# Four fused layers: label bias by TensorE in the graph layer, a folded projection and 64-key scores in the second layer, another order in the last

**Trace summary.** One profiled execution on the slowest core, in us unless ns is written; L12 is line 12 of the kernel. 1 busy time (PEld: TensorE's weight loads), 2 busy tenths in 40 slices (PEclk: granted clock), 3 DMA queues, 4 the chain that ended last, 5 costly groups with the idle time before them and its releaser, 6 DMA issues. The chain is left out here.

```text
span 3357.7 us, 49365 instructions
## 1 busy us (share of the span) xinstructions
PE 2875.2 (86%) x20152; PEld 2057.6 (61%) x20152; DVE 2014.4 (60%) x2444; ACT 1408.3 (42%) x2065; POOL 1341.3 (40%) x947
## 2 busy tenths in 40 slices
PE   4899999968999999978887886788888888888888
PEld 3566666657777777745554554465666666666666
DVE  5666777633455545368888887455555555555553
ACT  1233333324444444444555552444444444444443
POOL 1355455524443333322222223544444444444442
PEclk8899999979999999989999897799999999999999
DMA  5000000010000000010001000000000000000000
GB/s 199 10 0 0 0 0 0 0 47 1 1 0 0 0 0 0 1 58 23 23 23 34 23 23 26 1 7 7 7 7 7 7 7 11 10 7 7 7 7 13
DMA packets 17026, 50.98 MB, mean 15 GB/s; under 512 B 1489, under 2 KB 7505, under 8 KB 16593
## 3 DMA queue, kind: packets, MB, share of 16 engines
q1 hardware_dynamic: 16848, 48.45, 4.1%
HBM read 40.05 MB, written 8.39 MB: 14 GB/s over the span
## 5 line engine op out<-in xcount | busy, mean ns | idle before, releaser
L551 POOL TENSOR_TENSOR l_h_low<-l_h,l_h_high 128x512 fp32r<-128x512 f32 x256 | 374.9, 1472 | 342.5 <-ACT l_h_high L546 342.4
L1755 POOL TENSOR_TENSOR l_h_low<-l_h,l_h_high 128x512 fp32r<-128x512 f32 x128 | 178.3, 1393 | 434.1 <-ACT l_h_high L1699 434.1
L544 ACT ACTIVATE l_h<-l_psh,bias_columns 128x512 f32<-128x512 f32 x256 | 175.7, 686 | 324.2 <-PE l_psh L466 323.4
L1325 POOL TENSOR_TENSOR l_scores<-l_scores,l_sums 128x640 f32<-128x640 f32 x64 | 85.8, 1341 | 452.1 <-DVE l_sums L1416 452.1
L466 PE MATMUL l_psag<-l_m_high,l_fc_high 128*128 128x512 f32 x512 | 241.7, 472 | 0.5 <-DVE l_m_low L505 0.5
L466 PE MATMUL l_pso<-l_h_high,l_w_high 128*128 128x512 f32 x512 | 228.7, 447 | 0.0
L466 PE MATMUL l_psh<-l_m_high,l_w_high 128*128 128x512 f32 x512 | 210.2, 411 | 14.5 <-issue 8.1
L466 PE MATMUL l_psag<-l_m_high,l_fc_low 128*128 128x512 f32 x512 | 210.3, 411 | 0.0
L466 PE MATMUL l_pso<-l_h_low,l_w_high 128*128 128x512 f32 x512 | 203.5, 397 | 0.0
L466 PE MATMUL l_psh<-l_m_high,l_w_low 128*128 128x512 f32 x512 | 203.5, 397 | 0.0
L466 PE MATMUL l_pso<-l_h_high,l_w_low 128*128 128x512 f32 x512 | 203.1, 397 | 0.0
(11 more groups left out here) (317 smaller groups left out, 7301.9 us busy)
## 6 DMA issues: line engine op xcount, KB each, us to landing
l_adj<-in_adj SPq DMA_DIRECT2D x16, 880.0 KB, 4.6
x_all<-in_x SPq DMA_DIRECT2D x16, 512.0 KB, 3.6
out_x<-x_all SPq DMA_DIRECT2D x16, 512.0 KB, 2.6
weights_a<-in_L_cond_W SPq DMA_DIRECT2D x2, 1024.0 KB, 16.5
l_w<-in_L_cond_mlp_w SPq DMA_DIRECT2D x2, 1024.0 KB, 6.3
weights_a<-in_L_cond_w_fc SPq DMA_DIRECT2D x1, 2048.0 KB, 7.4
x_all<-in_L_cond_Wm SPq DMA_DIRECT2D x1, 1536.0 KB, 7.3
x_all<-in_L_cond_film_w SPq DMA_DIRECT2D x2, 512.0 KB, 9.2
```

Source lines behind the costliest of these rows:

```text
L544: self.nc.scalar.activation(self.h[:, b], self.ps_h[:, j % 2], self.func, bias=self.b1[:, j:j + 1]).then_inc(self.act.sem, 1)
L551: self.nc.gpsimd.tensor_tensor(self.h_low[:, b], self.h[:, b], self.h_high[:, b], ALU.subtract).then_inc(self.low.sem, 1)
L1325: nc.gpsimd.tensor_tensor(a, a, r, ALU.mult).then_inc(g_pn.sem, 1)
L1755: nc.gpsimd.tensor_tensor(hidden_low[:, j % 2], hidden[:, j % 2], hidden_high[:, j % 2], ALU.subtract).then_inc(f_low.sem, 1)
```

**Timings so far.**

| what | value |
|---|---|
| time, median of 3 | 3355.94 us (3353.7 to 3363.01) |
| profiled execution, its own time / span | 3359.46 us / 3357.7 us |
| busy of the span: PE, DVE, ACT, POOL | 86%, 60%, 42%, 40% |
| L1, 500 us in its middle (800 to 1300 us) | PE 484.15, DVE 249.20, ACT 240.24, POOL 196.21 us; clock 1.00 |
| L2, 300 us in its middle (1600 to 1900 us) | PE 240.37, DVE 267.20, ACT 156.54, POOL 76.56 us; clock 0.91 |
| L3, 1000 us in its middle (2200 to 3200 us) | PE 888.70, DVE 548.82, ACT 424.45, POOL 456.15 us; clock 0.95 |

**Computes.**

```python
# L1
Q = h @ q_w + q_b; K = h @ k_w + k_b; V = h @ v_w + v_b
scores = jnp.einsum('bnd,bmd->bnm', Q, K) * D ** (-0.5)      # 64 x 64 per sequence
out = jnp.einsum('bnm,bmd->bnd', softmax(scores), V)
x = x_in + (out @ proj_w + proj_b)
# L2, for both directions
aff = jnp.einsum('bnhd,bmhd->bnhm', qh, kh) * (1.0 / np.sqrt(dh))   # m < 20
mask = cond_adj[:, :, None, :] > 0
aff = jnp.where(mask, aff, NEG) + label_bias[:, :, None, :]         # NEG = -9e15
w = softmax(aff)
```

**Patch.** In L1 the value weight is multiplied by the projection weight once, before the first group, so the values come out projected; the value bias goes through the projection into one bias. The step "proj" and the copy of the attention ahead of it are gone. Scores are computed for each sequence alone (64 keys), two sequences stacked on the partitions; the mask is gone, and the scale moves into the exponential.

In L2 the label bias, with -9e15 where the mask hides a key, is split into a rounded high part and the rest, and TensorE adds both to the bank of scores by products with a unit matrix. VectorE reads the maximum straight from the bank. ScalarE now adds the output bias ("biased"). Each engine's order in the slots is a list of its own.

In L0 and L3 only the lists of the order change; that of L3 changes much.

```diff
             def scores(pe, n, w):                                   # L1
-                for p in range(NP):
-                    c = slice(p * P, (p + 1) * P)
-                    for k in range(KT):
-                        last = nc.tensor.matmul(ps_a[:, c], q[:, k, c], k_[:, k, c], start=(k == 0), stop=(k == KT - 1))
+                for c in range(2):
+                    for b in range(2):
+                        for k in range(KT):
+                            for h in range(2):
+                                tok, at = ((2 * c + h) * 2 + b) * S, (2 * c + b) * S
+                                last = nc.tensor.matmul(ps_a[h * S:(h + 1) * S, at:at + S], q[:, k, tok:tok + S], k_[:, k, tok:tok + S],
+                                                        start=(k == 0), stop=(k == KT - 1))
...
             def attend(pe, n, w):                                   # L1
-                for p in range(NP):
-                    for t in range(KT):
-                        last = nc.tensor.matmul(ps_f[:, t, p * P:(p + 1) * P], vt[:, p, t * P:(t + 1) * P], pt[:, p], start=True, stop=True)
+                for t in range(KT):
+                    for p in range(NP):
+                        for b in range(2):
+                            rows, at, h = slice(b * S, (b + 1) * S), (t * NP + p) * S, p % 2
+                            last = nc.tensor.matmul(ps_f[:, b, at:at + S], vt[rows, p, t * P:(t + 1) * P], pt[rows, p // 2, h * S:(h + 1) * S],
+                                                    start=True, stop=True)
-            def out_project(pe, n, w):
-                pe.wait_ge(s_o.sem, s_o.after(n))
+            def fold_projection(pe):
                 for t in range(KT):
-                    last = product(ps_f[:, t], K["l1_wo"], h_in[:, w], t)
-                last.then_inc(s_pm.sem, 1)
+                    for k in range(KT):
+                        last = nc.tensor.matmul(ps_h[:, 0, t * D:(t + 1) * D], K["l1_wvT"][:, k, t * P:(t + 1) * P], K["l1_wo"][:, k], start=(k == 0), stop=(k == KT - 1))
...
             def scores(pe, n, p, u):                                # L2
-                g_a0.wait(pe, n, p - 1)
+                pe.wait_ge(g_llow.sem, g_llow.after(n))
+                g_sub.wait(pe, n, p - 1)
+                for r in range(2):
+                    for part in (lbias_high, lbias_low):
+                        both = part[:, u, p].rearrange("p (d m) -> p d m", m=NGT).unsqueeze(1).broadcast_to([P, H // 2, DIRS, NGT])
+                        nc.tensor.matmul(by_head(r)[..., 0:NGT], unit[:], both, start=(part is lbias_high), stop=False)
...
             def softmax_a(v, n, p, u):                              # L2
-                nc.vector.tensor_tensor(a, by_head(ps_s[:]), spread(keep), ALU.mult).then_inc(g_a0.sem, 1)
-                nc.vector.tensor_tensor(a, a, spread(lbias), ALU.add).then_inc(g_a1.sem, 1)
-                nc.vector.reduce_max(mx[:, p % 2], flat, AX.X).then_inc(g_mx.sem, 1)
+                nc.vector.reduce_max(mx[:, p % 2], scores, AX.X).then_inc(g_mx.sem, 1)
...
-    ("norm1.square", dict(act=12)), ("norm1.sum", dict(pool=12)), ("exp3", dict(act=13)),
+    act={0: "qk2", 3: "qk3", 7: "exp0", 8: "norm1.square", 9: "exp1 t0", 11: "pv0", 12: "exp2 t1", 13: "pv1 exp3", 14: "t2", 16: "pv2", 17: "t3 pv3",
+        19: "norm2.square", 23: "m_high qk0 qk1"},
+    pool={0: "perm0", 2: "perm1", 4: "perm2 perm3", 5: "kb0 kb1", 7: "kb2", 9: "sum0", 10: "kb3 sum1", 12: "norm1.sum sum2", 13: "norm1.invert",
+        14: "sum3", 18: "norm2.sum", 22: "norm2.invert"},
```

More of the change, by code:

```diff
@@ L584, in tensor_end, with three_stage @@
         return end
-def three_stage(engine, who, table, steps, part, parts, end=None, unrolled=False):
-    after = [[name for name, at in table if at.get(who) == g] for g in range(parts)]
-    early = {name for name, at in table if at.get("ahead") == 2}
+def three_stage(engine, who, order, steps, part, parts, end=None, unrolled=False):
+    after = [order[who].get(g, "").split() for g in range(parts)]
+    early = set(order["early"].split())
     assert sum(map(len, after)) == len(steps), (who, sorted(steps), after)
@@ L619, in three_stage @@
     body(NG - 1, None, None, 1)
[L623 to L642, removed]
+L0_ORDER = dict(
+    pe={4: "c norm1.mean", 8: "norm1.variance norm2.mean", 10: "norm1.spread", 11: "norm2.variance", 14: "norm2.spread", 15: "b"},
+    act={4: "norm1.square", 8: "norm2.square", 14: "m_high"},
+    pool={4: "norm1.sum", 6: "norm1.invert", 8: "norm2.sum", 9: "norm2.invert", 15: "turn_in scan"},
+    dve={0: "norm1.sum", 2: "norm1.center", 4: "skip norm2.sum", 6: "norm1.guard", 8: "norm2.center norm1.apply", 10: "norm2.guard", 12: "norm2.apply",
+        13: "m_low", 15: "turn_in scan"},
+    early="b turn_in scan")
@@ new lines @@
+L1_ORDER = dict(
+    pe={0: "scores v", 5: "transposes", 7: "norm1.variance attend", 9: "norm1.spread", 12: "norm2.variance", 14: "norm2.spread", 15: "qk"},
+    act={0: "exp v", 3: "norm1.square", 5: "transposes", 9: "norm2.square", 12: "in_high", 14: "m_high", 15: "k"},
+    pool={3: "norm1.sum", 5: "norm1.invert", 9: "norm2.sum", 11: "norm2.invert"},
+    dve={0: "softmax_a", 1: "softmax_b", 5: "norm1.guard", 6: "attend", 9: "norm1.apply", 11: "norm2.guard", 12: "in_low",
+        13: "norm2.apply", 14: "q m_low"},
+    early="in_high in_low q qk k")
@@ L914, in transposes @@
                 pe.wait_ge(s_pn.sem, s_pn.after(n))
-                for p in range(NP):
-                    last = nc.tensor.transpose(ps_a[:, p * P:(p + 1) * P], sc[:, p], K["ident"])
+                for c in range(2):
+                    last = nc.tensor.transpose(ps_a[:, c * P:(c + 1) * P], sc[:, 2 * c:2 * c + 2].rearrange("p a m -> p (a m)"), K["ident"])
                 last.then_inc(s_tm.sem, 1)
@@ L921, in attend @@
                 pe.wait_ge(s_v.sem, s_v.after(n))
-                for p in range(NP):
-                    for t in range(KT):
-                        last = nc.tensor.matmul(ps_f[:, t, p * P:(p + 1) * P], vt[:, p, t * P:(t + 1) * P], pt[:, p], start=True, stop=True)
+                for t in range(KT):
[4 more added lines that the diff above has]
+                                                    start=True, stop=True)
                 last.then_inc(s_om.sem, 1)
-            def out_project(pe, n, w):
-                pe.wait_ge(s_o.sem, s_o.after(n))
+            def fold_projection(pe):
                 for t in range(KT):
-                    last = product(ps_f[:, t], K["l1_wo"], h_in[:, w], t)
-                last.then_inc(s_pm.sem, 1)
-            steps = {"qk": queries_keys, "v": values, "scores": scores, "transposes": transposes, "attend": attend, "proj": out_project,
+                    for k in range(KT):
+                        last = nc.tensor.matmul(ps_h[:, 0, t * D:(t + 1) * D], K["l1_wvT"][:, k, t * P:(t + 1) * P], K["l1_wo"][:, k], start=(k == 0), stop=(k == KT - 1))
+                last.then_inc(fold_mm.sem, 1)
+                b0 = V["L1_cond_v_b"]
+                for t in range(KT):
+                    for k in range(KT):
+                        last = nc.tensor.matmul(ps_h[:, 1, t:t + 1], K["l1_wo"][:, k, t * P:(t + 1) * P], bias[:, b0 + k:b0 + k + 1], start=(k == 0), stop=(k == KT - 1))
+                last.then_inc(fold_mm.sem, 1)
+            fold_projection(pe)
+            steps = {"qk": queries_keys, "v": values, "scores": scores, "transposes": transposes, "attend": attend,
                      **n1.steps("pe", "norm1"), **n2.steps("pe", "norm2")}
-            three_stage(pe, "pe", L1_TABLE, steps, ff.part("pe", pe), 2 * HJ, ff.tensor_end(pe))
+            three_stage(pe, "pe", L1_ORDER, steps, ff.part("pe", pe), 2 * HJ, ff.tensor_end(pe))
         @block.scalar
@@ L1017, in softmax_b @@
                 v.wait_ge(s_rr.sem, s_rr.after(n))
-                nc.vector.tensor_tensor(sc[:], sc[:], rs[:].unsqueeze(2).broadcast_to([P, NP, P]), ALU.mult).then_inc(s_pn.sem, 1)
+                nc.vector.tensor_tensor(sc[:], sc[:], rs[:].unsqueeze(2).broadcast_to([P, NP, S]), ALU.mult).then_inc(s_pn.sem, 1)
             def attended(v, n, w):
                 v.wait_ge(s_om.sem, s_om.after(n))
-                b0 = V["L1_cond_v_b"]
+                s_ffo.wait(v, n, -2)
+                by_batch = lambda a: a.rearrange("p (a b s) -> p b a s", b=2, s=S)
                 for t in range(KT):
[L1025 to L1033, removed]
+                    for b in range(2):
+                        a = ps_f[:, b, t * NP * S:(t + 1) * NP * S].rearrange("p (a s) -> p a s", s=S)
+                        last = nc.vector.scalar_tensor_tensor(by_batch(x1[:, w, t])[:, b], a, proj_bias[:, t:t + 1], by_batch(x_all[:, n, t])[:, b], ALU.add, ALU.add)
                 last.then_inc(s_x1.sem, 1)
@@ L1045, in in_low @@
                 nc.vector.tensor_tensor(h_low[:, w], h_in[:, w], h_high[:], ALU.subtract).then_inc(g_low.sem, 1)
```

(114 more changed lines are left out.)

139 lines of the change are left out of this document (58 added, 81 removed).

**Effect.** New time over old: 0.9071, so faster.

The changed kernel takes 3046.69 us (median of 4 runs, 3043.62 to 3050.22) against 3359.48 us measured beside it; the ratio is 0.9071, 95% interval 0.905 to 0.9091. The profiled execution of after took 3050.22 us, its span is 3048.4 us.

The account below looks back on a forecast made before the run. The prediction took TensorE to bound the second layer and VectorE, then TensorE, the graph layer. Gains of about 60, some 40 and, from halved TensorE waits in the last layer, 50 us led to 3206 us, 8 in 10 between 3130 and 3280.

Parts of the forecast that it names:

- all three places: Gains forecast in the second layer, about 60 us, the graph layer, some 40 us, and the last layer, 50 us.
- the mechanism: Second layer: TensorE is the bound, so 5 us a group less work there shortens the kernel, 80 us over 16 groups.
- the output projection: Second layer: taking this step away saves TensorE 3.3 us a group.
- nearly half of scores and attention: Second layer: half the multiplications stay, overlapping on array halves; nearly half of 1.95 and about 1.9 us goes.
- new waits: Second layer: VectorE, the next engine, is at half load and gets lighter, so some new waiting eats 10 us.
- folding the weights: Second layer: combining the weights before the first group costs 8 us.
- The graph layer: the step that failed: Graph layer: VectorE loses 122 us of passes, TensorE with about 120 us idle becomes the bound; some 40 us gained.
- the bias products fill 64 of it: Graph layer: four added TensorE products per slot, estimated at 0.25 us each, cost 64 us in all.
- The last layer: the step that failed: Last layer: earlier squaring and GpSimd's earlier sum halve TensorE's waits of 42.6 and 31.9 us per 1000; 50 us gained.
- The other side: Whole kernel: strongest way to a slower result, about 3390 us; chance of slower 0.05.
- bias products at half rate: Graph layer, slower case: the added products take 128 us, more than TensorE's idle time.
- waits that move on to later transposes: Last layer, slower case: the new order only moves the waits to later transposes, with 60 us more.

**Why the prediction was wrong.**

The main cause of the 309 us is that TensorE stopped waiting in its in-order queue, in the graph layer (L2) and the last layer (L3), and so also kept its full clock. These two layers gave 233.8 us: TensorE's time without work in them fell from 316.2 to 128.0 us, and its busy time from 1606.4 to 1560.8 us although 39 us of bias products were added. With the bias on TensorE and nearly the old order of the slots (the four stretches of a group in which each engine has its list of steps) 77.7 of the graph layer's 114.5 us came; with three moves in the last layer's old order 132.5 us came, against 119.3 for the whole new order. Only the second layer (L1), 77.8 us, won mainly by less arithmetic. The forecast, 3206 us with a range of 3130 to 3280, had the direction and all three places, and half of the gain; 3046.69 us lies well under it.

**The second layer: the mechanism was right, the waits went the other way.** The forecast took 5 us a group off TensorE (the output projection, two transposes, nearly half of scores and attention), 80 us, and then took 18 us back for new waits and for folding the weights, to arrive at 60. Measured are 77.8 us. TensorE's busy time fell by 65.1 us, folding included, and its time without work did not grow by 10 us but fell by 12.7, from 55.7 to 43.0. The period of a group fell from 41.3 to 36.6 us (the final additions from 815.4 to 1434.3 us before and from 810.1 to 1358.9 after, 15 periods). In the detail two terms were wrong, one each way, so that their sum came near is partly luck. The attention's products gained nothing, 2.0 against 2.05 us a group. The projection was read as 3.3 us a group, 39.5 us over twelve; that row holds 88 records, eight a group, so it is 3.6 us over eleven. No run changed the parts of this layer one at a time, so whether the 12.7 us of waits went with the arithmetic or with the order stays open.

**The graph layer: the step that failed.** It said: TensorE has 120 us of idle time, the bias products fill 64 of it, so it becomes the bound and some 40 us are gained. TensorE did become the bound, busy 98% in the layer's middle, and its time without work over the whole layer went from 138.3 to 28.1 us. Two terms were mis-sized. The bias products lengthen the kernel by 28 us, measured by leaving them out, and not by 64; in TensorE's busy time they are 39 us, 0.15 us each instead of 0.25. The estimate took the length of a record for the time that it adds, and neighbours overlap. And the busy time of before was taken as fixed work. It was not: the same 7328 records of products took 488.2 us before and 444.9 us in the changed kernel without the bias products. After each stop of some 5.3 us at the row sum (the product that sums each token's features) the next eight transposes took 1.97 us instead of 1.09, at a granted clock of 0.50 in that stretch; the three steps right behind the stop took 2.3 us a group longer than the same ones elsewhere, some 36 us over 16 groups. So 110 us without work, plus 43 us of slow products, minus 39 us of bias products, are the 114.5 us that were measured. The forecast charged 64, and without a word another 16, against 120, and nothing for the clock.

VectorE's lighter load and the order gave this together, and neither alone gives all. With the mask and the bias back on VectorE in the new slots the layer took 577.4 us, with VectorE busy 92% and a stop of 2.6 us a group at the row sum: there the lighter load is worth 65.3 us, and the new order (with the output bias on ScalarE) the other 49.2. With the bias on TensorE in the old slots it took 602.4 us, of which a badly placed split of the bias was part, though TensorE's stop at the row sum was down from 5.3 us a group to 0.7; with that split and VectorE's label sums moved earlier it took 548.9 us. With both as in the change it took 512.1 us; before, 626.6 us.

VectorE's load also fell by more than the two passes that the forecast counted, 122 us: in the layer it went from 538.4 to 369.4 us. Before, 15 of the 64 subtractions of the maximum took 3.26 to 3.29 us instead of 0.83, and 48 of the 64 additions of the label bias took 1.04 to 1.32 us. In the trace exactly these ran beside an instruction of GpSimd, and none of the short ones did; together they lost 57 us. After the change half of the subtractions run beside GpSimd and all 64 take 824 to 826 ns, now with the scores read from PSUM. With the mask back on VectorE in the new slots the loss was still 40 us, nearly all of it in the additions: the order had for the most part only moved it to another pass.

**The last layer: the step that failed.** It counted two waits of TensorE, for the sum of squares and for normalised scores, 74.5 us in 1000, and let half of them go, 50 us in all. A third was on the same list and was left out:

```profile
PE l_pso L466 <- POOL l_h_low L1755: 34.2, 13, 2.6
```

Here the first product of the second feed-forward matrix waited for the last hidden tile, whose rounding stood behind the rounding of m (the normalised input of the feed-forward) in ScalarE's list. Over the whole layer the three waits took 147.9 us. Three moves, one for each, left 21.9 us of them and made the layer 132.5 us shorter in the old order: TensorE's time without work fell by 87.6 us, since some 38 us of other waits came, and the same 7040 records of products took 45 us less (1118.2 to 1073.2), at a mean clock of 0.97 instead of 0.93. So the waits went nearly whole, not by half, and the forecast had put the clock at nothing. One of the moves alone, m behind the hidden tile, gave 31.6 us: its wait went, 0.83 us a group came back, and the products took about as long as before (1114.2 us); in one group of the trace the slow stretch has moved to another wait. The gains per wait don't add up one by one: the clock came back with all three moves and not with this one. The other two moves were not run alone, nor any two together.

**The other side.** The way to a slower time was bias products at half rate and waits that move on to later transposes. The products were cheaper than estimated. One wait did move on, 1.9 us a group for the fourth subtraction, since the new order puts those scores right ahead of the variance; it may be part of the 13 us by which three moves alone are better in that layer than the whole order. That share was not measured by itself.

**What to carry to other kernels.**

Where an engine works through a fixed list, read every row of its waits and look, on the engine that it waits for, at what stands just ahead of the awaited step: a step that itself waits, at the head of a queue, is the thing to move. In this kernel three such moves gave 4% without touching any arithmetic. Busy time of TensorE measured beside regular stops is not fixed work; compare one product right after a stop with the same product elsewhere, and add the difference to what the stop costs. The cost of an added product is what its neighbours move apart, here 0.11 to 0.15 us, not the length of its record, here 0.31 to 0.35 us. And where VectorE's passes of one form differ in length, look at what GpSimd does beside the long ones.

**What the runs showed of the hardware.**

- The granted clock fell to 0.50 (the 1.2 GHz level) for some microseconds after stops of 2.6 to 5.3 us. Whether a stop does it isn't a matter of its length alone: the same 2.46 us left the clock at 1.00 in the kernel before and were followed by a window of 4 us at 0.64 with one other wait removed, and in the changed kernel a stop of 1.9 us is followed by such a window at 0.59. The Trainium skill (TensorE: Matmul & The Clock Gate, "Part 1: The HAM clock gate") says that the clock is gated by how busy the array has been, with these two levels; this trace agrees on the levels.
- A pass of VectorE over the same 128x640 elements with both inputs in SBUF lasted 824 to 827 ns in all 49 cases with no instruction of GpSimd beside it, and 3261 to 3289 ns in all 15 cases beside GpSimd's product over 128x1760 elements. Where its large input is in PSUM it lasted 824 to 826 ns in all 64 cases, 32 of them beside GpSimd. The Trainium skill (GPSIMD Engine Reference, "1. Specifications") says that GpSimd shares its SBUF interfaces with VectorE, with contention where a VectorE instruction has two SBUF inputs. The rows agree with that; no run took GpSimd's work away.
- Halving the rows of the attention's products gained nothing: 32 records a group with 64 rows and 64 columns, 128 weight columns each, took 2.0 us, with 188 ns per weight load, as long as 16 records with 128 rows and 128 columns. The scores went from 1.95 to 1.15 us a group, with all 128 rows and 32 records of 64 by 64 outputs instead of 16 of 128 by 128.
